# A vision tower on one core: first FFN layer in plain float32, token-wise work on ScalarE, another order on every engine

## What was changed

The first layer becomes one float32 matmul per position, with a contraction of 64: tile 0 of the tokens lies in partitions 0 to 63, tile 1 in 64 to 127, and the weights, loaded twice, in both. The rounding of the weights and the two-part split of the tokens go; the gate's weights lie block-diagonally, so that four float32 matmuls replace eight float32r ones. Centring the tokens, the second normalisation (both before on GpSimd), scaling the attention and the last scaling (before on VectorE) become eight ScalarE instructions each, one per block of 64 channels, with bias and scale per token. The tokens' sums of squares are accumulated by ScalarE, eight instructions each, instead of by VectorE. Every engine's list has new positions.

```diff
-        xs = [sb(f"xs{i}", [P, N], F32R) for i in range(2)]
+        xs = [sb(f"xs{i}", [P, W]) for i in range(2)]
...
             def hidden(s, par, q):
...
-                if q < TILES:
-                    pe.wait_ge(lo_ready, 2 * s + q + 1)
-                nc.tensor.matmul(ps[g % SRING][:, :], w1h[:, c * P:(c + 1) * P], xs[par][:, tile_of(q)],
-                                 start=True, stop=False)
-                nc.tensor.matmul(ps[g % SRING][:, :], w1l[:, c * P:(c + 1) * P], xs[par][:, tile_of(q)],
-                                 start=False, stop=True).then_inc(s_done, 1)
+                if q == 0:
+                    pe.wait_ge(xs_ready, s + 1)
+                rows = slice(q % TILES * C, (q % TILES + 1) * C)
+                nc.tensor.matmul(ps[g % SRING][:, :], w1f[rows, c * P:(c + 1) * P], xs[par][rows, :],
+                                 start=True, stop=True).then_inc(s_done, 1)
...
             def gate_logits(k, par):
-                pe.wait_ge(lo_ready, 2 * k + 2)
-                for b in range(T):
-                    last = nc.tensor.matmul(pb[:, 2 * b * NE:2 * (b + 1) * NE], xs[par][:, columns(b)],
-                                            gwr[:, :], start=True, stop=True)
+                pe.wait_ge(xs_ready, k + 1)
+                for j in range(TT):
+                    last = nc.tensor.matmul(pb[:, 2 * j * NE:2 * (j + 1) * NE], xs[par][:, j * P:(j + 1) * P],
+                                            gw2[:, :], start=True, stop=True)
...
-            def low_weights():        # GpSimd: w1l = w1f - w1h
-            def center_tokens(k, par):        # GpSimd, one instruction
-            def center_again(k):
-            def scale_again(k):
...
-            def round_weights():      # ScalarE: gwr, w1h
...
+            def center_tokens(k, par):
+                act.wait_ge(mean1_ready, k + 1)
+                wait(act, ht_turned, k)
+                for t in range(T):
+                    last = nc.scalar.activation(hcen[:, block_of(t)], h[par][:, block_of(t)], ACT.Identity,
+                                                bias=nmean1[:, t:t + 1])
+                last.then_inc(hcen_ready, 1)
+
+            def square_tokens(k, par):
+                for t in range(T):
+                    last = nc.scalar.activation(sqt[:, block_of(t)], h[par][:, block_of(t)], ACT.Square,
+                                                bias=nmean1[:, t:t + 1], accum_out=ss1[:, t:t + 1])
+                last.then_inc(ss1_ready, 1)
...
+            def scale_attention(k, par):
...
+                for t in range(T):
+                    last = nc.scalar.activation(osc[:, block_of(t)], pa[:, block_of(t)], ACT.Copy,
+                                                scale=rstd1[par][:, t:t + 1])
...
+            def normalise_again(k):
...
+                for t in range(T):
+                    last = nc.scalar.activation(xn[k % 3][:, block_of(t)], h2[:, block_of(t)], ACT.Identity,
+                                                bias=shift2[:, t:t + 1], scale=rstd2[:, t:t + 1])
...
-            def round_hi(k, par, half):
+            def copy_x(k, par):
                 act.wait_ge(x_turned, k + 1)
+                wait(act, s_done, STEP * (k - 1))
+                nc.scalar.activation(xs[par][:, :], pb[:, :], ACT.Copy).then_inc(xs_ready, 1)
...
             def square_last(k):
                 act.wait_ge(yc_ready, k + 1)
-                nc.scalar.activation(sq3[:, :], yc[:, :], ACT.Square).then_inc(sq3_ready, 1)
+                for t in range(T):
+                    last = nc.scalar.activation(sq3[:, block_of(t)], yc[:, block_of(t)], ACT.Square,
+                                                accum_out=ss3[:, t:t + 1])
...
+            def scale_last(k):
...
+                for t in range(T):
+                    last = nc.scalar.activation(yn[:, block_of(t)], yc[:, block_of(t)], ACT.Copy,
+                                                scale=rstd3[:, t:t + 1])
...
-            def head_offsets(k):      # VectorE
-            def square_offsets(k):
-            def token_parts(k):
-            def token_squares(k):
-            def scale_attention(k, par):
-            def split_lo(k, par, half):
-            def add_hi_part(k):
-            def squares_last(k):
-            def scale_last(k):
+            def shift_again(k):
+                dve.wait_ge(rstd2_ready, k + 1)
+                nc.vector.scalar_tensor_tensor(shift2[:, :], stats2[:, :, 0], -1.0, rstd2[:, :], ALU.mult,
+                                               ALU.mult).then_inc(shift2_ready, 1)
```

More of the change, by code:

```diff
@@ L30 @@
 F32 = mybir.dt.float32
-F32R = mybir.dt.float32r
 U32 = mybir.dt.uint32
@@ L107, in tower @@
         kwv = sb("kwv", [C, 2])
[L108 to L111, removed]
+        gw2 = sb("gw2", [P, 2 * NE])
+        b1s = sb("b1s", [P, CHUNKS])
         w1f = sb("w1f", [P, CHUNKS * P])
-        w1h = sb("w1h", [P, CHUNKS * P], F32R)
-        w1l = sb("w1l", [P, CHUNKS * P], F32R)
         w2f = sb("w2f", [P, CHUNKS * C])
@@ L140, in tower @@
         hss = sb("hss", [P, GROUPS])
-        tss = sb("tss", [P, GROUPS])
+        sqt = sb("sqt", [P, T * C])
         ss1 = sb("ss1", [P, T])
@@ L158, in tower @@
         stats2 = sb("stats2", [P, T, 2])
-        cen2 = sb("cen2", [P, T * C])
         std2 = sb("std2", [P, T])
         rstd2 = sb("rstd2", [P, T])
+        shift2 = sb("shift2", [P, T])
         xn = [sb(f"xn{i}", [P, T * C]) for i in range(3)]
         hb = [sb(f"hb{i}", [P, T * C]) for i in range(2)]
-        xs = [sb(f"xs{i}", [P, N], F32R) for i in range(2)]
-        part = sb("part", [P, T * NE])
+        xs = [sb(f"xs{i}", [P, W]) for i in range(2)]
         logit = sb("logit", [P, T * NE])
@@ L204, in tower @@
         sparse_in, b2_in = sem("sparse_in"), sem("b2_in")
-        hi_weights, ffn_weights, pos_ready, kv_weights, ones_ready, zero_ready = (
-            sem(x) for x in ("hi_weights", "ffn_weights", "pos_ready", "kv_weights", "ones_ready",
-                             "zero_ready"))
+        pos_ready, kv_weights, ones_ready, zero_ready = (
+            sem(x) for x in ("pos_ready", "kv_weights", "ones_ready", "zero_ready"))
         nb1_ready, b1d_ready, means_ready, centred, products_ready, bias_summed, out_weights = (
@@ L211, in tower @@
         loaded, stored = sem("loaded"), sem("stored")
[L212 to L217, removed]
+        embedded, h_ready, sums_ready, hmean_ready, mean1_ready = (
+            sem(x) for x in ("embedded", "h_ready", "sums_ready", "hmean_ready", "mean1_ready"))
+        sum1_ready, hc_ready, sq1_ready, hss_ready, ss1_ready, std1_ready, hstd_ready = (
+            sem(x) for x in ("sum1_ready", "hc_ready", "sq1_ready", "hss_ready", "ss1_ready",
+                             "std1_ready", "hstd_ready"))
         rstd1_ready, den_ready, rden_ready, n_ready, hcen_ready = (
@@ L223, in tower @@
                              "am_ready"))
[L224 to L229, removed]
+        attended, osc_ready, h2_ready, halves_ready, stats_ready = (
+            sem(x) for x in ("attended", "osc_ready", "h2_ready", "halves_ready", "stats_ready"))
+        std2_ready, rstd2_ready, shift2_ready, xn_ready, hb_ready = (
+            sem(x) for x in ("std2_ready", "rstd2_ready", "shift2_ready", "xn_ready", "hb_ready"))
+        x_turned, xs_ready = sem("x_turned"), sem("xs_ready")
         logits_done, logit_ready, top_ready, topi_ready, topf_ready, gap_ready, egap_ready = (
@@ L240, in tower @@
         y_pairs, y_copied, f_done = (sem(x) for x in ("y_pairs", "y_copied", "f_done"))
-        yc_ready, sq3_ready, ss3_ready, std3_ready = (
-            sem(x) for x in ("yc_ready", "sq3_ready", "ss3_ready", "std3_ready"))
+        yc_ready, ss3_ready, std3_ready = (sem(x) for x in ("yc_ready", "ss3_ready", "std3_ready"))
         rstd3_ready, yn_ready, yg_ready, res_ready = (
@@ L252, in tile_of, with block_of @@
             return slice(q % TILES * W, (q % TILES + 1) * W)
-        def columns(b):
-            return slice(b % 2 * W + b // 2 * P, b % 2 * W + (b // 2 + 1) * P)
         def blocks(buf):
             return buf[:, :].rearrange("p (t c) -> p t c", t=T)
+        def block_of(t):
+            return slice(t * C, (t + 1) * C)
         def heads(buf):
@@ L287, in load_later_constants @@
                 sp.dma_start(kvaug[C:C + 1, :], kv_bias.unsqueeze(0)).then_inc(embed_in, 16)
-                for dst, src in ((per_row_sb, per_row), (w1f, w1), (w2f, w2)):
-                    sp.dma_start(dst[:, :], src[:, :]).then_inc(ffn_in, 16)
+                sp.wait_ge(zero_ready, 3)
+                for row in range(2):
+                    half = slice(row * C, (row + 1) * C)
+                    sp.dma_start(gw2[half, row * NE:(row + 1) * NE], per_row[half, 0:NE]).then_inc(ffn_in, 16)
+                for dst, src in ((b1s[:, :], per_row[:, NE:NE + CHUNKS]), (w1f[:, :], w1[:, :]),
+                                 (w2f[:, :], w2[:, :])):
```

(144 more changed lines are left out.)

126 lines of the change are left out of this document (22 added, 104 removed).

## The program it belongs to

```python
h = patches @ W.T + b + pos_embed                 # 16 batches, 1024 tokens, 64 channels
x = layernorm(h)
k = head_ln(x, kln_weight, kln_bias)              # 8 heads of 8 channels
v = head_ln(x, vln_weight, vln_bias)
kv = einsum('bhnd,bhne->bhde', k, v) / N
h = h + x @ kv + x                                # per head, plus the residual
x = layernorm(h)
logits = x @ gate_w + gate_b                      # 16 experts, the best 2 by softmax
hid = relu(einsum('bsh,ehf->bsef', x, w1) + b1)   # F = 128 per expert
y = x + sum over the 2 chosen experts of weight * (hid @ w2 + b2)
h = h + (layernorm(y) * gamma + beta)
```

## The kernel as it stood

| what | value |
|---|---|
| median of three runs | 713.13 us |
| the profiled execution: its time, its span | 713.78 us, 711.9 us |
| TensorE matmul, busy (share) | 642.4 us (90%) |
| VectorE, busy (share) | 577.2 us (81%) |
| GpSimd, busy (share) | 419.4 us (59%) |
| ScalarE, busy (share) | 230.6 us (32%) |
| mean granted TensorE clock | 0.974 of full speed |
| embedding of one batch (L923): 4 float32 matmuls of 128 columns, 8 records | starts from 334.0 to 334.8 us |
| ScalarE copy of 65 x 64 (L442), root of 128 x 8 (L430) | mean 219 ns, 288 ns |

### Profiler output for the unedited kernel

How to read it: one execution, slowest core, us unless ns; L and a number is a source line. 1 busy time by engine, 2 the same in 40 slices (tenths; PEclk the granted TensorE clock), 3 DMA queues, 4 the chain that set the end, 5 groups by cost and what they waited for, 6 DMA issues and landing times. The chain is left out here.

```text
span 711.9 us, 10051 instructions
## 1 busy us (share of the span) xinstructions
PE 642.4 (90%) x3136; PEld 352.4 (49%) x3136; DVE 577.2 (81%) x1587; ACT 230.6 (32%) x420; POOL 419.4 (59%) x332
## 2 busy tenths in 40 slices
PE   2276999999999999999999999999999999999994
PEld 2263545455454545554555555545454554454451
DVE  4677888989798988979798898979889897949452
ACT  2022233333323333342324333332333333232331
POOL 2423566657566765756576565656666575657463
PEclk9858999999999999999999999999999999999998
DMA  4000000000010000100000000000000000000000
GB/s 164 15 16 0 1 1 6 26 1 29 1 31 0 31 1 0 30 1 30 1 31 0 1 31 1 29 1 30 1 13 19 0 16 1 15 1 16 1 16 15
DMA packets 5703, 11.17 MB, mean 16 GB/s; under 512 B 881, under 2 KB 1170, under 8 KB 5522
## 3 DMA queue, kind: packets, MB, share of 16 engines
q1 hardware_dynamic: 5266, 10.24, 4.4%
q10 hardware_dynamic: 288, 0.25, 0.1%
q0 software_dynamic: 96, 0.04, 0.0%
HBM read 6.33 MB, written 4.19 MB: 15 GB/s over the span
## 5 line engine op out<-in xcount | busy, mean ns | idle before, releaser
L382 POOL TENSOR_TENSOR hg<-rl,gt 128x512 f32<-128x512 f32 x192 | 248.8, 1318 | 174.2 <-ACT rl L491 174.2
L996 PE MATMUL ps<-xs,w1h 128*128 128x512 f32 x512 | 228.0, 445 | 29.1 <-DVE hg L759 27.2
L1011 PE MATMUL py<-hg,w2s 128*64 128x512 f32 x1024 | 251.8, 607 | 0.4 <-POOL hg L382 0.3
L759 DVE SCALAR_TENSOR_TENSOR hg<-ps,nb,gt 128x512 f32<-128x512 f32 x320 | 231.5, 735 | 19.2 <-PE ps L998 18.4
L998 PE MATMUL ps<-xs,w1l 128*128 128x512 f32 x512 | 203.6, 398 | 0.0
L491 ACT ACTIVATE rl<-ps,per_row_sb 128x512 f32<-128x512 f32 x192 | 124.1, 682 | 177.5 <-PE ps L998 176.2
L996 PEld LDWEIGHTS ps<-xs,w1h 128*128 128x128 f32 x512 | 96.8, 189 | 138.3 <-issue 63.3
L1011 PEld LDWEIGHTS py<-hg,w2s 128*64 128x64 f32 x1024 | 61.9, 136 | 121.8 <-issue 95.6
L998 PEld LDWEIGHTS ps<-xs,w1l 128*128 128x128 f32 x512 | 97.3, 190 | 11.8
L358 POOL TENSOR_TENSOR egap<-fixed_sb,gap 128x8 f32<-128x8 f32 x16 | 26.4, 1648 | 36.5 <-DVE gap L704 36.5
L677 DVE TENSOR_TENSOR xs<-pb,xs 64x512 fp32r<-64x512 f32 x32 | 22.0, 689 | 27.9 <-ACT xs L454 27.4
(11 more groups left out here) (103 smaller groups left out, 717.1 us busy)
## 6 DMA issues: line engine op xcount, KB each, us to landing
xin<-in_patches SPq DMA_DIRECT2D x16, 256.0 KB, 2.6
out<-res SPq DMA_DIRECT2D x16, 256.0 KB, 2.0
w1f<-in_w SPq DMA_DIRECT2D x1, 1024.0 KB, 6.8
w2f<-in_w SPq DMA_DIRECT2D x1, 512.0 KB, 7.6
posb<-in_pos SPq DMA_DIRECT2D x1, 256.0 KB, 4.4
fixed_sb<-in_fixed ACTq DMA_DIRECT2D x1, 140.0 KB
vectors_sb<-in_vectors ACTq DMA_DIRECT2D x1, 104.0 KB, 3.8
wt<-in_tok_w POOLq DMA_DIRECT2D x2, 16.0 KB, 4.6
```

The costliest lines, as they stand in the source:

```text
L382: nc.gpsimd.tensor_tensor(hg[g % GRING][:, :], rl[n % 2][:, :], gt[par][:, tile_of(q)], ALU.mult).then_inc(gated_pool, 1)
L759: nc.vector.scalar_tensor_tensor(hg[g % GRING][:, :], ps[g % SRING][:, :], nb1[:, c:c + 1], gt[par][:, tile_of(q)], ALU.max, ALU.mult).the ...
L996: nc.tensor.matmul(ps[g % SRING][:, :], w1h[:, c * P:(c + 1) * P], xs[par][:, tile_of(q)], start=True, stop=False)
L1011: last = nc.tensor.matmul(py[tile * C:(tile + 1) * C, :], w2s[:, c * C:(c + 1) * C], hg[(g + tile) % GRING][:, :], start=c == 0, stop=c == ...
```

## On the chip

New time over old: 1.1318, so slower.

The changed kernel takes 807.5 us (median of four runs, 806.92 to 808.28) against 713.55 us before: a ratio of 1.1318, 95% interval 1.1298 to 1.1337, so 94 us slower. The profiled execution has a span of 805.3 us and a mean granted TensorE clock of 0.954 of full speed (before 0.974).

The account below looks back on a forecast made before the run. TensorE was taken to set the pace, with VectorE, 81% busy, as second limit and source of its gaps. 713 - 20 (gaps) - 5 (start) + 4 (ScalarE) = 692 us, range 662 to 722.

Parts of the forecast that it names:

- 20 us of vanished gaps: Steady part: with VectorE relieved, two thirds of TensorE's 29.1 us idle before first hidden-layer products vanish, minus 20 us.
- 5 us at the start: Start of the kernel: the rounding and splitting of weights goes, minus 5 us.
- 4 us given back: ScalarE's 48 added block operations a batch, some 10 us, delay a ReLU now and then and lengthen the tail, plus 4.
- the two row halves run together: First hidden layer on TensorE: two tiles' products on different row halves overlap, about 0.94 us a pair, TensorE's work unchanged.
- this rival: First hidden layer: row halves do not overlap, 1.87 us a pair, about 930 us; chance of slower by over 0.2%: 0.22.

## Looking back

### Why the prediction was wrong

The prediction was 692 us, by 20 us of vanished gaps, 5 us at the start and 4 us given back; measured were 807.5. In the trace, between the first and the last hidden product, TensorE's matmuls took 692 us instead of 615 (from start to start, without the idle gaps), the gaps 40 instead of 29; the start grew by 3.0 us and the end by 2.7. Of the 77 us of added matmul time, products that ran without their partner explain about 50 and the lower clock at most 20, both estimates.

The change has two costs of nearly the same size, and one kernel for each shows them: the plain float32 first layer alone, in the old order, took 764.85 us (plus 51.8 us beside 713.08), and the new order with its ScalarE work, with matmuls of the old number and size, took 753.12 us (plus 40.0). Their sum, 91.8 us, is nearly the whole loss of 94. That it fits so closely is partly luck: with the layer alone 302 of the 1024 records of hidden products ran without a partner, in the change 210.

- **That the two row halves run together, so that the pair keeps its price of 0.94 us and TensorE's work stays as it is.** This is the step that failed. The halves do run together: four positions (a position is one chunk's product with one tile) in a row take 1.92 us, 0.48 each. But only when both products are ready next to each other. One that finds no partner takes 1.05 us, where the two float32r matmuls of a position took 0.47 us inside a run and 0.56 to 0.64 alone between other tasks. In the changed list four TensorE tasks (the gram matrix, the gate logits, the products with V and K) stand between an even position and its odd partner, and VectorE frees single buffers late; 210 of 1024 hidden records ran alone, about 50 us. The old list parts them too, which cost little then: with the plain float32 layer in that list it is 302 records, and the kernel is 51.8 us slower although from 100 to 700 us the clock stays full and TensorE is busy 98.8% of the time. Moving just those four tasks by one position brought the lone records to 120 and the time from 807.5 to 780.96 us. The prediction had this rival only as all or nothing, at 930 us; it is a matter of how many pairs are parted.
- **That a lighter VectorE lets two thirds of the 29.1 us of gaps vanish.** The size was not far off for the wait it looked at: waits for emptied buffers fell by 15 us, from 27.2 to 12.4. But a new wait of 32.0 us came, for the attention matrix, where it was 1.7 us before. The prediction put the new order of every engine at nothing and gave no reason; the order with its ScalarE work, on the old matmuls, cost the 40.0 us. VectorE's mean load (56% of the span) does not tell where its work stands: around positions 20 to 25 its list is dense (busy 3.79 of 4 us from 423 us on). Taking that wait away did not help: with the matrix made earlier on VectorE the wait fell to 2.1 us, waits for buffers rose to 36.3 us, lone records to about 340, and the time was 813.07 us. So the wait itself is not the cause; VectorE's crowding at those positions is the more likely one, but that is not shown: a kernel with that work spread out was not run.
- **The clock.** The prediction had no term for it. After a stretch with TensorE busy 2.35 of 4 us the granted clock was 0.50 for the next 3; 46.8 us of the stretch from the first to the last hidden product were at that level (1.2 of 2.4 GHz), 6.9 before, which is at most 20 us. With the old matmuls in the new order it was 41.0 us, with the new layer in the old order 8.6, and with the wait for the attention matrix taken away 13.7, so it goes with the gaps of the new order.
- **The start, minus 5 us, and ScalarE, plus 4.** The first hidden product came at 55.9 us instead of 52.9, so the start became longer; the stretch after the last one grew by 2.7 us. ScalarE's added busy time was foreseen well (181.7 us, 11.4 a batch, against some 10), its effect was not. With the 48 block operations a batch as six wide ones (one block's scales for all) the kernel took 786.49 us, 21.0 less, of which 8.9 lie in the start. How the 40 us of the order divide between its positions and its ScalarE work was not tested apart.

### What to carry to other kernels

A matmul on half of the array's rows has two prices, and which one is paid is decided by the instruction list and by when the buffers come free: keep the two halves next to each other, put other tasks only after the second, and count lone records in the trace before trusting the half price. Before an order is changed, the load of an engine has to be read position by position, because its share of the span says nothing on where TensorE will wait. When a wait at the top of the list is removed, look at what stood behind it on the same engine first.

### What the runs showed of the hardware that was not expected

- A change between half-row, half-column and full-array matmuls costs about 0.1 us on either side of it: the four slots of hidden products from 385.69 us in the changed kernel, between full-array and half-column matmuls, take 0.53, 0.43, 0.43 and 0.53 us, the four half-column slots behind them 0.48, 0.43, 0.43 and 0.53. The Trainium skill (TensorEngine Tiling (Array Packing), section "Key Properties") says that changing the tiling mode drains the engine; by that rule a change costs time, and the trace agrees, with these 0.1 us.
- A float32 matmul on half the rows takes no less time than one on all rows: alone between other forms it costs 1.05 us for 512 columns, where the embedding's full-array matmuls cost about 0.23 us per 128 columns, so 0.93 us for 512 (an estimate).
- ScalarE's sums of squares by block need a second instruction each. Groups by line of the changed kernel, ScalarE (busy us, mean ns | idle time before):

```profile
...
L390 ACT ACTIVATE sqt<-h,nmean 128x64 f32<-128x64 f32 x128 | 42.4, 332 | 0.0
...
L418 ACT ACTIVATE osc<-pa,rstd 128x64 f32<-128x64 f32 x128 | 27.3, 313 | 3.6 <-PE pa L869 3.6
...
L390 ACT ACTIVATION_READ_ACCUMULATOR sqt<-h,nmean 128x1 f32 x128 | 23.9, 187 | 0.0
...
```

Each square with a sum is followed by a read of the accumulator of 187 ns, so eight of them take about 2.6 us (square at 381.85, next task at 384.49 us), while eight plain scalings (from 385.06 us) take 1.70 us.
